# A two-layer graph network's last eight output strips, in two rounds of four strips with 8 KB load rows

### What does this kernel compute?

```python
# layer 0
u = par_u[0] * par_u[1] * (diag_u[:, None] * ego_u @ W_u) + ego_u
i = par_i[0] * par_i[1] * (diag_i[:, None] * ego_i @ W_i) + ego_i
e = jnp.concatenate([u, i], axis=0)
h = adj @ (adj.T @ e)
h = layernorm(h) * ln_gamma + ln_beta + res
x = layernorm(x + h)
# layer 1
deg = adj.sum(axis=0) + 1.0
dinv = jnp.where(deg > 0, jax.lax.rsqrt(deg), 0.0)
z = dinv[:, None] * (x @ W)
out = relu(dinv[:, None] * (adj.T @ z + z) + b)
x = layernorm(x + out)
```

### What was edited?

Strips 2 to 9 are taken in two rounds of four strips. A wide piece is one row block by 2048 columns (1 MB again, rows of 8 KB); TensorE takes two such pieces together, waits for both, and adds them into four banks. The last eight pieces (before: four) are four row blocks by 512 columns, so strips 6, 7, 8 and 9 each end two pieces after the one before. The turned sum of a strip is written into the strip's own bank, so in `turn_o` the product with `ident` now stands behind the wait for ScalarE's copy. In the tail, `turn_o` of a strip is issued after the first piece of the strip that follows, where before `turn_o` of strip 8 came right after strip 8's own last piece.

```diff
--- before.py
+++ after.py
@@ -29,7 +29,12 @@
 FIRST = [(0, 0), (0, 1), (0, 2), (0, 3), (1, 0), (1, 1), (1, 2), (1, 3), (0, 4), (0, 5), (1, 4), (1, 5),
          (0, 6), (0, 7), (1, 6), (1, 7), (0, 8), (1, 8), (0, 9), (1, 9)]
 FIRST_LOADS = [(s, q) for s, q in FIRST if s == 0 or q >= NF]
-TAIL = (NJ // RES - 1, RES * NQ - 4)
+
+WIDE = 4
+PLACES = RES * NQ
+LOADS = (NJ - RES) // WIDE * NB
+TAIL = LOADS - WIDE * 2
+ACC = [0, 1, 2, 3, 6, 7, 0, 1, 4, 5]
 
 
 def build(nc, x, adj, W_u, diag_u, par_u, W_i, diag_i, par_i, gamma, beta, W1, b1, out):
@@ -59,7 +64,6 @@
         slot = [sb(f"slot{i}", [P, NF, CB, JW]) for i in range(2)]
         last_slot = sb("last_slot", [P, NQ - NF, CB, JW])
         turned = sb("turned", [P, 4, NQ - NF, CB, JB, Q32])
-        WB = CB // RES
         X = sb("X", [P, NB, F])
 
 
@@ -121,7 +125,7 @@
         t_turn = bank[6][:, 0:JB * (F + 1)].rearrange("p (b f) -> p b f", f=F + 1)
         h_turn = [bank[5 + i].rearrange("p (b f) -> p b f", f=F) for i in range(2)]
         sums = bank[7][:, 0:2 * GB].rearrange("p (w b) -> p w b", w=2)
-        o_turn = [bank[4 + i][:, 0:JB * F].rearrange("p (b f) -> p b f", f=F) for i in range(2)]
+        o_turn = [bank[i][:, 0:JB * F].rearrange("p (b f) -> p b f", f=F) for i in ACC]
         x_turn = [bank[3], bank[4]]
         xw_pair = [psum[:, 0:2, :], psum[:, 6:8, :]]
         y_turn = bank[3]
@@ -237,12 +241,16 @@
             return place(m)[2] + k + (1 if FIRST[m] in FIRST_LOADS else 0)
 
 
-        pair = [place(m)[0].rearrange("p k j -> p (k j)").rearrange("p (b j) -> p b j", b=WB) for m in range(RES * NQ)]
-
-        def tail_part(m):
-
-            i = m - TAIL[1]
-            return NQ - 2 + i % 2, NJ - RES + i // 2
+        wide = [place(m)[0].rearrange("p k j -> p (k j)") for m in range(PLACES)]
+
+        def wide_landed(n):
+            m = n % PLACES
+            return place(m)[1], loads_to(n // PLACES + 1, m) * 16
+
+        def tail_part(n):
+
+            i = n - TAIL
+            return NQ - 2 + i % 2, NJ - WIDE + i // 2
 
         block = ctx.enter_context(nc.Block())
 
@@ -291,15 +299,15 @@
                     sp.wait_ge(h_done, 2)
                 load(place(m)[0], place(m)[1], q, s)
 
-            for k in range(1, NJ // RES):
-                for m in range(RES * NQ):
-                    sp.wait_ge(chunk_swept, (k - 1) * RES * NQ + m + 1)
-                    view, landed, _ = place(m)
-                    if (k, m) >= TAIL:
-                        load(view, landed, *tail_part(m))
-                    else:
-                        sp.dma_start(pair[m], adj_rows[:, m // 2, m % 2 * WB:(m % 2 + 1) * WB,
-                                                       k * RES * JW:(k + 1) * RES * JW]).then_inc(landed, 16)
+            for n in range(LOADS):
+                sp.wait_ge(chunk_swept, n + 1)
+                view, landed, _ = place(n % PLACES)
+                if n >= TAIL:
+                    load(view, landed, *tail_part(n))
+                else:
+                    J = RES + n // NB * WIDE
+                    sp.dma_start(wide[n % PLACES], adj_rows[:, n % NB // CB, n % CB, J * JW:(J + WIDE) * JW])\
+                      .then_inc(landed, 16)
 
         @block.gpsimd
         def _(pool):
@@ -483,15 +491,15 @@
 
             def copy_oT(J):
 
-                swept = (J // RES + 1) * RES * NQ
                 if J < RES:
-                    act.wait_ge(chunk_swept, swept - RES + 1 + J)
+                    act.wait_ge(chunk_swept, PLACES - RES + 1 + J)
                     act.wait_ge(h_turned, NG)
                 else:
-                    act.wait_ge(chunk_swept, swept - (2 if J == NJ - RES else 0))
+                    before_tail = 2 * (NJ - 1 - J) if J >= NJ - WIDE else 0
+                    act.wait_ge(chunk_swept, PLACES + ((J - RES) // WIDE + 1) * NB - before_tail)
                     act.wait_ge(o_turned, J - RES + 1)
                 nc.scalar.activation(turn[J % RES][:, :].rearrange("p (k j) -> p k j", k=CB),
-                                     bank[J % 4].rearrange("p (j k) -> p k j", k=CB), ACT.Copy).then_inc(oT_ready, 1)
+                                     bank[ACC[J]].rearrange("p (j k) -> p k j", k=CB), ACT.Copy).then_inc(oT_ready, 1)
 
             def finish(J):
                 par_ = J % RES
@@ -503,12 +511,15 @@
                 act.dma_start(out_rows[:, J, :], Y[1][:, par_ * JB:(par_ + 1) * JB, :].rearrange("p b f -> p (b f)"))\
                    .then_inc(out_stored[par_], 16)
 
-            for k in range(NJ // RES - 1):
-                for s in range(RES):
-                    copy_oT(k * RES + s)
-                for s in range(RES):
-                    finish(k * RES + s)
-            for J in range(NJ - RES, NJ):
+            for J in range(RES):
+                copy_oT(J)
+            for J in range(RES):
+                finish(J)
+            for J in range(RES, RES + WIDE):
+                copy_oT(J)
+            for J in range(RES, RES + WIDE):
+                finish(J)
+            for J in range(RES + WIDE, NJ):
                 copy_oT(J)
                 finish(J)
             for i in range(2):
@@ -691,7 +702,7 @@
                     dve.wait_ge(x1_ready, NG)
                 if J >= 1:
                     dve.wait_ge(out_ready, J)
-                v.tensor_tensor(o, o_turn[i], rows(dinv[:, blocks], JB), ALU.mult).then_inc(o_read, 1)
+                v.tensor_tensor(o, o_turn[J], rows(dinv[:, blocks], JB), ALU.mult).then_inc(o_read, 1)
                 dve.wait_ge(o_read, J + 1)
                 after(1, v.tensor_tensor(o, o, feat(bias_b, JB), ALU.add))
                 after(2, v.scalar_tensor_tensor(o, o, 0.0, X[:, blocks, :], ALU.max, ALU.add))
@@ -946,32 +957,33 @@
                     last = sweep(bank[s], view, b)
                 last.then_inc(chunk_swept, 1)
 
-            def pair_sweep(k, m):
-
-                pe.wait_ge(place(m)[1], loads_to(k, m) * 16)
-                for s in range(RES):
-                    for b in range(m * WB, (m + 1) * WB):
-                        last = mm(bank[(k * RES + s) % 4][half[b % 2], :], E[:, b, :],
-                                  pair[m][:, b % WB, s * JW:(s + 1) * JW], start=(b < 2), stop=(b >= NB - 2))
+            def wide_sweep(n):
+
+                for i in (n, n + 1):
+                    pe.wait_ge(*wide_landed(i))
+                for s in range(WIDE):
+                    for i in (n, n + 1):
+                        b = i % NB
+                        last = mm(bank[ACC[RES + n // NB * WIDE + s]][half[b % 2], :], E[:, b, :],
+                                  wide[i % PLACES][:, s * JW:(s + 1) * JW], start=(b < 2), stop=(b >= NB - 2))
+                        if s == WIDE - 1:
+                            last.then_inc(chunk_swept, 1)
+
+            def tail_sweep(n):
+
+                pe.wait_ge(*wide_landed(n))
+                q, J = tail_part(n)
+                view = place(n % PLACES)[0]
+                for b in range(q * CB, (q + 1) * CB):
+                    last = sweep(bank[ACC[J]], view, b)
                 last.then_inc(chunk_swept, 1)
 
-            def tail_sweep(m):
-
-                view, landed, _ = place(m)
-                q, J = tail_part(m)
-                pe.wait_ge(landed, loads_to(TAIL[0], m) * 16)
-                for b in range(q * CB, (q + 1) * CB):
-                    last = sweep(bank[J % 4], view, b)
-                last.then_inc(chunk_swept, 1)
-
             def turn_o(J):
 
-                if J >= RES:
-                    pe.wait_ge(o_read, J - RES + 1)
-                mm(bank[4 + J % RES][:, 0:JB * F], ident[:, :], E[:, J * JB:(J + 1) * JB, :], start=True, stop=True)
                 pe.wait_ge(oT_ready, J + 1)
+                mm(bank[ACC[J]][:, 0:JB * F], ident[:, :], E[:, J * JB:(J + 1) * JB, :], start=True, stop=True)
                 for jb in range(JB):
-                    last = mm(o_turn[J % RES][:, jb, :], turn[J % RES][:, jb * P:(jb + 1) * P], fold[:, :],
+                    last = mm(o_turn[J][:, jb, :], turn[J % RES][:, jb * P:(jb + 1) * P], fold[:, :],
                               start=False, stop=True, skip_group_check=True)
                 last.then_inc(o_turned, 1)
 
@@ -1027,19 +1039,20 @@
             project_y(4)
             first_round(6)
 
-            for k in range(1, NJ // RES):
-                if k >= 2:
-                    pe.wait_ge(oT_ready, (k - 1) * RES)
-                for m in range(RES * NQ):
-                    if (k, m) < TAIL:
-                        pair_sweep(k, m)
-                    else:
-                        tail_sweep(m)
-                    if m == 1:
-                        for s in range(RES):
-                            turn_o((k - 1) * RES + s)
-                    if (k, m) == (TAIL[0], TAIL[1] + 1):
-                        turn_o(NJ - RES)
+            for n in range(0, TAIL, 2):
+                if n == NB:
+                    pe.wait_ge(o_read, RES)
+                wide_sweep(n)
```

(10 more changed lines are left out.)

### What did one profiled run look like?

One profiled execution on the slowest core, in us unless ns is written; L12 is line 12 of the kernel. 1 busy time (PEld: TensorE's weight loads), 2 busy tenths in 40 slices (PEclk: granted clock), 3 DMA queues, 4 the chain that ended last, 5 costly groups with the idle time before them and its releaser, 6 DMA issues.

```text
span 640.1 us, 10729 instructions
## 1 busy us (share of the span) xinstructions
PE 600.1 (94%) x4785; PEld 235.2 (37%) x4785; DVE 334.5 (52%) x355; ACT 138.8 (22%) x208; POOL 108.4 (17%) x126
## 2 busy tenths in 40 slices
PE   6989999999999999999999999999999999978775
PEld 5433333333333333333333335554343434313112
DVE  3789467768767776876675782644140402103004
ACT  2015060421506042150605117311000101001001
POOL 3006051240705122050503104100000000000000
PEclk9989999999999999999999999999999999999998
DMA  7998299959778694977879497699999999999991
GB/s 256 387 377 291 98 363 377 388 189 351 269 268 298 240 387 163 372 266 259 290 256 387 150 387 266 244 349 338 383 409 410 410 411 409 412 409 410 412 396 63
DMA packets 86002, 204.82 MB, mean 320 GB/s; under 512 B 4539, under 2 KB 7099, under 8 KB 85957
## 3 DMA queue, kind: packets, MB, share of 16 engines
q1 hardware_dynamic: 84196, 202.77, 85.1%
q10 hardware_dynamic: 1760, 1.38, 0.6%
HBM read 202.82 MB, written 1.31 MB: 319 GB/s over the span
## 4 chain that ended last, share of the span: by engine, by line
PE 76%; DMA 14%; DVE 7%; POOL 1%; ACT 1%; issue 1%; SPq 0%; ACTq 0%; DVEq 0%; POOLq 0%
PE psum L751 28%; PE psum L861 21%; PE psum L954 12%; DMA slot<-in_adj_dram 9%; PE psum L869 6%; DMA last_slot<-in_adj_dram 4%; DVE slot L583 3%; PE psum L795 2%; PE psum L745 2%; PE psum L974 1%; POOL turned L354 1%; DVE turn L562 1%; PE psum L722 1%; PE psum L934 1%; PE psum L922 1%; DVE last_slot L583 1%
## 5 line engine op out<-in xcount | busy, mean ns | idle before, releaser
L583 DVE STREAM_TRANSPOSE slot<-slot 128x2048 f32<-128x2048 f32 x80 | 177.7, 2279 | 75.9 <-PE psum L751 75.9
L751 PE MATMUL psum<-slot,E 128*64 128x512 f32 x768 | 173.8, 603 | 3.0 <-DVE slot L589 2.6
L861 PE MATMUL psum<-slot,T 32*64 32x512 f32 x2560 | 142.5, 590 | 0.0
L354 POOL COPY turned<-last_slot 32x1024 f32<-32x1024 f32 x80 | 84.4, 1055 | 285.8 <-DVE last_slot L583 281.5
L954 PE MATMUL psum<-slot,E 128*64 128x512 f32 x512 | 115.0, 596 | 10.5 <-DMA slot<-in_adj_dram 9.7
L751 PEld LDWEIGHTS psum<-slot,E 128*64 128x64 f32 x768 | 53.2, 138 | 114.4 <-issue 113.4
L404 ACT ACTIVATE turned<-last_slot 32x1024 f32<-32x1024 f32 x80 | 84.3, 1054 | 40.6 <-DVE last_slot L583 38.9
L861 PEld LDWEIGHTS psum<-slot,T 32*64 32x64 f32 x2560 | 55.9, 132 | 84.4 <-issue 84.4
L694 DVE TENSOR_TENSOR T<-psum,dinv 128x256 f32<-128x256 f32 x10 | 4.2, 425 | 144.1 <-PE psum L974 143.7
L395 ACT ACTIVATE T<-T 32x256 f32<-32x256 f32 x60 | 24.8, 414 | 224.1 <-DVE T L567 222.9
L954 PEld LDWEIGHTS psum<-slot,E 128*64 128x64 f32 x512 | 35.2, 137 | 86.5 <-issue 60.0
(11 more groups left out here) (110 smaller groups left out, 268.4 us busy)
## 6 DMA issues: line engine op xcount, KB each, us to landing
slot<-in_adj_dram SPq DMA_DIRECT2D x152, 1024.0 KB, 14.3
last_slot<-in_adj_dram SPq DMA_DIRECT2D x30, 1024.0 KB, 7.7
turned<-in_adj_dram SPq DMA_DIRECT2D x10, 1024.0 KB, 15.1
X<-in_x_dram SPq DMA_DIRECT2D x5, 256.0 KB, 5.1
out_dram<-T ACTq DMA_DIRECT2D x10, 128.0 KB, 5.8
T<-in_L_gnn_W_u_dram ACTq DMA_DIRECT2D x2, 16.0 KB, 2.9
T<-in_L_gnn_W_i_dram ACTq DMA_DIRECT2D x2, 16.0 KB, 4.6
beta_b<-in_L_gnn_ln_beta_dram SPq DMA_DIRECT2D x1, 32.0 KB, 11.5
```

The source lines that it names most:

```text
L354: nc.gpsimd.tensor_copy(turned[c * Q32:(c + 1) * Q32, a].rearrange("p h k j r -> p (h k j) r"), last_blocks[a * Q32:(a + 1) * Q32, :, c, : ...
L583: v.transpose(parts, parts).then_inc(chunk_cut, 1)
L751: return mm(acc[half[b % 2], :], E[:, b, :], view[:, b % CB, :], start=(b < 2), stop=(b >= NB - 2))
L861: last = mm(acc[half[h], a, :], T[step % 2][rows_a, jb, (c - a) % 4, :], slot[step % 2][rows_a, h:NF:2, :, cols], start=False, stop=False, ...
```

### What were the times without the change?

| what | value |
|---|---|
| time, median of 3 | 639.91 us (639.69 to 640.78) |
| profiled execution | 641.78 us, span 640.1 us |
| PE busy | 600.1 us (94%) |
| DVE / ACT / POOL busy | 334.5 / 138.8 / 108.4 us |
| DMA | 204.82 MB, mean 320 GB/s |
| chain that ended last | PE 76%, DMA 14%, DVE 7% |
| core traffic from 464 us to 608 us | 409 to 412 GB/s |

### What was expected?

The prediction took the transfers to set the pace where the change acts, with TensorE waiting for them. Its terms, -5.2 + 0.6 + 6.5 = +1.9 us, gave about 641.8 us, range 638.3 to 646.5 us.

### Faster or slower?

Run time went up by 0.51%.

The changed kernel is slower: its time is 1.0051 times the time before (95% interval 1.0036 to 1.0065), with medians of 643.70 us and 640.09 us; 0.51% of 640 us is 3.3 us. The profiled span grew from 640.1 to 641.7 us. Counted from that sweep, the span's end came after 180.3 us before and 183.2 us after, 2.9 us later.

What follows compares the result with a forecast made beforehand.

Steps and rivals of the forecast that it cites:

- faster loads: Reloads of the 72 wide pieces: 8 KB rows save 0.07 us a piece, 5.2 us in all.
- four more pieces with 2 KB rows: Tail loads: four more pieces with 2 KB rows give back 4 x 0.14 = 0.6 us.
- 6.5 us lost at the end: Tail: strip 9's copy late by 7.2 us instead of 1.2 us, its own turn 0.55 us more; 6.5 us lost.
- halving the number of rows again: Wide loads: if the cost is one per row, saves about half of the earlier 0.14 us, 0.07 us a piece.
- all 72 wide pieces: Reloads: the 0.07 us saving was counted for 72 wide pieces, giving 5.2 us.
- the 180 us: Where the change acts: reloads run at about 410 GB/s for some 180 us and set the pace.
- TensorE wait for loads all that time: Reload stretch of some 180 us: TensorE waits for the loads between pieces.
- The forecast cycle of 7.1 us: Tail, ScalarE's copy and finish of each strip in order: the cycle grows from 6.5 us to 7.1 us.
- the product with ident: Turn of each tail strip: no longer hidden under the copy, it adds about 0.55 us to the cycle.
- The wait of the first strip's turn for one more piece: Tail, strip 6: its turn waits for one more piece, 2.1 us beyond its copy.
- the forecast had 6.0 us: Strip 9's copy: begins 23.4 us after strip 6's last sweep, loads end after 16.2 us; late by 7.2, not 1.2 us.

### Why the prediction had the direction and most of the size, and where it missed

The prediction was slower by 1.9 us, made of 5.2 us won by faster loads, 0.6 us given back by four more pieces with 2 KB rows, and 6.5 us lost at the end. Measured was 1.0051 times the time before, 3.3 us slower (0.36% to 0.65%, 2.3 to 4.2 us).

**The main cause is ScalarE's queue in the tail.** Four strips instead of two now go one by one through copy, turn and finish, and the copy of a strip stands on ScalarE's queue behind the finish of the strip before. Such a cycle takes 6.97 us, and the loads of a strip come every 5.4 us, so every strip falls further behind: the last copy began 6.7 us after its data could have been swept (an estimate, from pieces that land 2.70 us apart), where in the kernel before it was 1.2 us. With each copy put ahead of the finish of the strip before, and nothing else changed, the last copies came 5.42 us apart and the time fell to 0.9928 times that of the kernel before, 7.9 us under the changed kernel; the last turn, back at TensorE's full clock (see below), is part of these 7.9 us. So the length of the chain was not the limit; its order on one queue was. The Trainium skill's page "PSUM — Partial Sum Buffer" (Engine vs sequencer instructions) states that ScalarE's queue is strictly first in, first out. This trace agrees: the late copies each began only after the store of the strip before had been issued (617.33, then 617.77 us), with the data long there.

**The faster loads: right in kind and rate, too large in sum.** The prediction took from 2.70 us for a piece with 2 KB rows and 2.56 us with 4 KB rows that halving the number of rows again would save 0.07 us; the traffic rose from 410 to 422 GB/s, which is 2.485 us for a piece of 1.049 MB, as forecast. The Trainium skill's page "DMA: Bandwidth & Descriptors" (Why small descriptors are slow (HBM only)) states a fixed overhead for each packet. The trace agrees in that each halving of the rows saved half of what the one before had saved (0.14, then 0.07 us); between 440 and 635 us the loads' queue moved 73.12 MB in 13,118 packets, where before it had moved 73.77 MB in 20,168.

The step that missed is the count: the prediction multiplied by all 72 wide pieces and got 5.2 us. With 4 KB rows put back alone, the first tail strip's copy came 4.2 us later by the traces (3.8 to 5.0 us, by which of four traces with 8 KB rows it is compared with), and the time grew by 3.0 us. From the first reloaded sweep at 458.49 us to about 597 us, where the traffic falls from 422 GB/s to the level of the 2 KB rows, some 139 us at 421 GB/s are about 56 wide pieces, and 56 x 0.07 us is 3.9 us (an estimate). The other sixteen came in before that, from 407 us on, when the traffic was not yet at 422 GB/s (331 to 397 GB/s between 440 and 460 us). The trace shows what paced those: SyncE, which issues the loads, waited 20 times, 48.4 us in all, for the sweeps of the first round that freed their places. No run was made to change that. The traffic of the kernel before showed it too: 405 GB/s and more lasted 156 us, 32 of 40 slices, and not the 180 us that the prediction took for it. Nor did TensorE wait for loads all that time, as the prediction had it, but only from about 558 us on; the loads set the pace even so, as their traffic never paused.

**The end: 6.5 us forecast, about 7.2 us found.** The forecast cycle of 7.1 us (6.54 us before, and 0.55 us for the product with ident that no longer hides under the copy) was 6.97 us, as that product cost 0.43 us. The wait of the first strip's turn for one more piece was 2.0 us against a forecast 2.1 us: with the turn put right after the strip's own last piece, the first gap between copies fell from 8.98 to 6.97 us, the others stayed at 6.97 us, and the time was 1.0005 times that before. The last copy is thus later by 6.7 - 1.2 = 5.5 us, where the forecast had 6.0 us; with 0.4 us for the product with ident and 1.3 us for the next point it makes 7.2 us. Without that next point it would be 5.9 us, so that the forecast came near in part by luck: terms 0.6 us too large stood in for one that was left out.

**What the prediction left out: TensorE's clock.** It let the last turn take what the earlier turns take. But the late copy left TensorE idle for 3.56 us before it, the granted clock fell from 1.00 to 0.50, and copy and turn together took 3.51 us instead of 2.22 us: 1.3 us, on the path that sets the end. With six matmuls put into that idle time the turn took 0.70 and 1.00 us again, instead of 1.22 and 1.81 us.

Sum by the runs: -4.2 + 0.6 (still the estimate) + 7.2 = +3.6 us, beside 3.3 us by the times and 2.9 us between the two traces counted from the first reloaded sweep. The two misses, 1.0 us fewer won and 0.7 us more lost, both pushed the same way. With 4 KB rows put back alone, what is left of the change is the end, the four extra pieces with 2 KB rows and the pieces taken in pairs: that took 1.0098 times the time before, 6.3 us (5.1 to 7.4 us), and 7.0 us by the traces, where the terms make 7.2 + 0.6 = 7.8 us. About 0.7 us of that lies in the trace of the kernel before, which reached its 75th reloaded piece 155.5 us after the first, and the run with 4 KB rows 155.2 us, although three of its pieces had 2 KB rows by then (3 x 0.14 us). So the sum is good to about 1 us, and the remainder of 0.3 us beside the times is within that.

### What carries over to other kernels?

When a change makes transfers faster and staggers more outputs at the end, compare the time of one finishing cycle with the time between two outputs by the loads; if the cycle is longer, every output more in the tail adds the difference (here 6.97 - 5.4 = 1.6 us a strip). Before shortening such a chain, look at what releases its first step: where the releaser is the previous item's last step, the order on that queue may be at fault. Here it was: issuing the next item's first step ahead of the wait for the previous item's finish took 7.9 us off here. Count a saving by transfer only over the stretch in which the transfers set the pace.

### What was not expected of the hardware?

TensorE's granted clock fell to 0.50 (1.2 GHz) after 3.56 us without work, between two stretches of matmuls, and the next 10 matmuls ran at that level; the run with 4 KB rows put back shows the same (3.56 us of idle time, then 1.22 and 1.80 us for the two groups of the last turn). After idle times of 1.84 and 1.85 us it mostly stayed at 1.00. In the run with six added matmuls, though, it fell to 0.57 during strip 8's turn, right after an idle time of 1.84 us, in the same order of work in which the changed kernel's trace shows 1.00 there. So the same order of work can pay 0.6 us at one place in one execution and nothing in another; what decides it, these traces (one of each kernel) do not show.
